# Local attentions on merged head products, scores turned ahead of the softmax, GpSimd subtracting the row maxima in the fused block

## The edit

The weights of a local attention are loaded into buffers that a later stage owns; for the inner one that happens during the full attention. The chip then forms two products per head, `qk` and `vo`, by 24 transposes and 32 matmuls (two row groups of 64 at a time): in the fused block in the first slot with an odd chunk, for the pass across in place of the plain reordering pass. Features are then x times `qk`, scores are x against them with keys on partitions, VectorE transposes the scores in 32x32 blocks from PSUM to SBUF, the softmax follows, the probabilities are transposed back and multiply the token tile itself, 32 rows at a time. The copy that takes the result out reorders it, and the output is 16 accumulating matmuls with `vo`. In the fused block GpSimd subtracts the maxima, VectorE takes them; slots are ordered anew and `fp4_rounds` is split in two. In the pass across, a step has two token blocks, each with 32 keys per group, GpSimd scales the probabilities and removes the diagonal (before, VectorE), and the separate query tile Q is gone.

```diff
+def merge_products(nc, pe, w, turned, banks, ident, merge_ps, merge_sb):
+    for s in range(MERGE_TURNS):              # 6
+        if s >= 4:
+            pe.wait_ge(merge_sb, s - 3)
+        for i in range(4):
+            n = 4 * s + i
+            raw = w["wqk"][:, n * P:(n + 1) * P] if n < 2 * HP else w["wv"][:, (n - 2 * HP) * P:(n - 2 * HP + 1) * P]
+            last = nc.tensor.transpose(banks[:, s % 4, i * P:(i + 1) * P], raw, ident[:, :])
+        last.then_inc(merge_ps, 1)
+    for s in range(MERGE_TURNS, MERGE_STEPS):  # 6 to 10
+        pe.wait_ge(merge_sb, max(s - 1, MERGE_TURNS))
+        for i in range(4):
+            at = (s - MERGE_TURNS) % 2 * 4 + i
+            for r in range(2):
+                rows = slice(64 * r, 64 * r + 64)
+                if s < MERGE_TURNS + 2:
+                    left, right = turned[rows, at, :], turned[rows, HP + at, :]
+                else:
+                    left, right = turned[rows, 2 * HP + at, :], w["wo"][rows, at, :]
+                last = nc.tensor.matmul(banks[:, s % 2 * 2 + r, i * P:(i + 1) * P], left, right, start=True, stop=True)
+        last.then_inc(merge_ps, 1)
```

The fused block, TensorE, ScalarE, GpSimd and VectorE:

```diff
             def features(t, c):
-                pe.wait_ge(t_sb, upto(t, 4, c - 5))
+                pe.wait_ge(t_sb, upto(t - 1, 4, c - 3))
+                pe.wait_ge(o_sb, upto(t - 2, 2, c // 2 - 1))
                 for i in range(4):
-                    last = nc.tensor.matmul(pt[:, c % 2, i * P:(i + 1) * P], w["wqk"][:, col:col + P], xs[:, t % 2, :],
+                    last = nc.tensor.matmul(p4[:, c, i * P:(i + 1) * P], w["qk"][:, 4 * c + i, :], xs[:, t % 3, :],
                                             start=True, stop=True)
             def scores(t):
-                for i in range(HP):
-                    for q in range(WPT):
-                        for r in range(2):
-                            last = nc.tensor.matmul(pS[lo:lo + W, r, i * W:(i + 1) * W], qT[64 * r:64 * r + 64, i, lo:lo + W],
-                                                    kT[64 * r:64 * r + 64, i, lo:lo + W], ...)
+                for q in range(WPT):
+                    lo = W * q
+                    last = nc.tensor.matmul(pS[lo:lo + W, :], xs[:, t % 3, lo:lo + W], yT[:, :, lo:lo + W], ...)
             def attend(t):
-                for i in range(HP):
-                    for r in range(2):
-                        last = nc.tensor.matmul(pO[64 * r:64 * r + 64, i // 4, (i % 4) * P:(i % 4 + 1) * P],
-                                                v[:, t % 4, col:col + HD], band[:, r * HP + i, :], start=True, stop=True)
+                for q in range(WPT):
+                    lo = W * q
+                    last = nc.tensor.matmul(p4[:, q, :], E[lo:lo + W, t, :], pT[lo:lo + W, :], start=True, stop=True)
-            def values(t):
-                ...
             def project(t, ...):
-                for i in range(HP):
-                    last = nc.tensor.matmul(y_bank, oT[:, i, :], w["wo"][:, i, :], ...)
+                for i in range(H):
+                    last = nc.tensor.matmul(y_bank, zT[:, t % 2, i, :], w["vo"][:, i, :], ...)
...
-            def make_band(t):                  # ScalarE, four copies of 32x512
-            def v_copies(t):                   # ScalarE, two copies of 128x512
-            def o_copy(t):                     # one copy of 128x1024
+            def o_copy(t, half):               # two copies of 128x1024
+                nc.scalar.copy(zT[:, t % 2, :, 2 * W * half:2 * W * half + 2 * W].rearrange("p h (w q) -> p h w q", q=W),
+                               p4[:, 2 * half:2 * half + 2, :].rearrange("p w (h q) -> p h w q", q=W)).then_inc(o_sb, 1)
...
+            def shift(t):                      # GpSimd
+                pool.wait_ge(maximal, upto(t))
+                nc.gpsimd.tensor_tensor(out=heads(z[:, :]), in0=heads(z[:, :]), in1=bcast(mx[:, :], W),
+                                        op=ALU.subtract).then_inc(shifted, 1)
...
             def maximum(t):                    # VectorE
-                nc.vector.tensor_reduce(mx..., S4, AX.X, ALU.max)
-                for r in range(2):
-                    last = nc.vector.tensor_tensor(out=z..., in0=S4[:, r], in1=bcast(mx...), op=ALU.subtract)
+                nc.vector.transpose(z[:, :], pS[:, :]).then_inc(s_T, 1)
+                nc.vector.tensor_reduce(mx[:, :], heads(z[:, :]), AX.X, ALU.max).then_inc(maximal, 1)
```

The pass across windows:

```diff
-    NS, G = NT // 2, 4; W = NWIN               # 64 keys
+    NS, G = NT // 2, 4; W, KB = W32, 2         # two blocks of 32 keys
             def scores(s):
+                for b in range(KB):
+                    for g in range(G):
+                        lo = W * g
+                        last = nc.tensor.matmul(pS[lo:lo + W, b, :], xs[:, s % 2, b, lo:lo + W], yT[:, :, lo:lo + W], ...)
             def attend(s):
+                for b in range(KB):
+                    for g in range(G):
+                        lo = W * g
+                        last = nc.tensor.matmul(p4[:, g, :], E[lo:lo + W, KB * s + b, :],
+                                                pT[lo:lo + W, b, :, :].rearrange("p h w -> p (h w)"),
+                                                start=(b == 0), stop=(b == KB - 1))
             x_transposes(0)
+            for s in range(-1, NS + 2):
+                if has(s, NS):
+                    scores(s)
+                if has(s + 1, NS):
+                    for c in range(4):
+                        features(s + 1, c)
+                if has(s + 2, NS):
+                    x_transposes(s + 2)
+                if has(s - 2, NS):
+                    project(s - 2)
+                if has(s - 1, NS):
+                    attend(s - 1)
...
 def window_stage(nc, E, weights, scratch, const):
-        reorder_pass(nc, "C_s_", [], [...] + queries)
-        across_pass(nc, E, Q, weights.w, const, prefetch=weights.feed("sa", "pf"))
+    merge_pass(nc, "C_s_", [...], weights.w, const["ident"])
+    across_pass(nc, E, weights.w, const, prefetch=weights.feed("sa", "pf"))
```

More of the change, by code:

```diff
@@ L669, in _ @@
             load_stacks(sp, scratch, stacks, stacked, 1, range(HPG), slice(0, SEQ))
+            for to, src in later:
+                sp.dma_start(to, src).then_inc(later_in, 16)
             for gi in range(2, NGRP):
@@ L1165, in attend @@
-                last.then_inc(o_ps, 1)
-            def values(t):
[L1168 to L1177, removed]
@@ L1239, in _ @@
             for t, even, odd in slots():
-                now, one, two, three = (has(t - i, NT) for i in range(4))
+                one, two, three = (has(t - i, NT) for i in range(1, 4))
                 if one:
@@ L1244, in _ @@
                 if has(odd, NCH):
-                    gates(odd)
-                if three:
-                    project(t - 3)
+                    turn_x(odd)
                 if one:
                     features(t - 1, 2)
+                if has(odd, NCH):
+                    gates(odd)
+                if one:
                     features(t - 1, 3)
-                if has(t + 1, NT):
-                    x_transpose(t + 1)
                 if has(odd, NCH):
                     ups(odd)
+                if odd == 0:
+                    merge_products(nc, pe, w, turned_w, p4, const["ident"], merge_ps, merge_sb)
+                if odd < 0 and has(t + 1, NT):
+                    x_transpose(t + 1, t - 4)
+                if one:
+                    scores(t - 1)
+                if two:
+                    attend(t - 2)
+                if three:
+                    project(t - 3, t + 1 if odd < 0 else t)
+                if odd >= 0 and has(t + 1, NT):
+                    x_transpose(t + 1, t - 3)
                 if has(even - 1, NCH):
                     turns(even - 1)
[L1257 to L1265, removed]
                     downs(even - 1)
@@ L1352, in _ @@
             for t, even, odd in slots():
-                now, one, two = (has(t - i, NT) for i in range(3))
+                one, two = has(t - 1, NT), has(t - 2, NT)
                 if one:
@@ L1356, in _ @@
                     copies(t - 1, 1)
+                if has(odd, NCH):
+                    nc.scalar.preload_act_table_set("silu_and_others")
+                    quants_T(odd)
+                if one:
+                    copies(t - 1, 2)
+                if has(odd, NCH):
+                    silu(odd)
+                    nc.scalar.preload_act_table_set("natural_log_exp_and_others")
+                if one:
+                    copies(t - 1, 3)
                 if has(odd - 1, NCH):
@@ L1361, in _ @@
                 if has(odd, NCH):
[L1362 to L1365, removed]
+                    signs_of_h(odd)
+                if odd == 0:
+                    for s in range(MERGE_STEPS):
+                        act.wait_ge(merge_ps, s + 1)
+                        nc.scalar.copy(*merge_copy(w, turned_w, p4, s)).then_inc(merge_sb, 1)
+                if two:
+                    o_copy(t - 2, 0)
```

(169 more changed lines are left out.)

359 lines of the change are left out of this document (119 added, 240 removed).

## The program it belongs to

```python
# x: (2, 2048, 128); each _L* works on _layernorm(x)
x = x + L0_attn(...)      # full attention, 16 heads of 8
x = x + L0_ffn(...)       # gated FFN on fp4-quantised activations and weights
x = x + L1_attn(...)      # the two local attentions
x = x + L1_ffn(...)       # 6 layers of rotary attention and gated FFN

# L1_attn uses this twice: 'la' inside windows of 32 tokens, 'sa' across the windows
def _mha(x, wqs, wks, wvs, pw, pb, g, b):          # wqs, wks, wvs: (16, 128, 64)
    q = einsum('mld,hdk->mhlk', x, wqs)
    k = einsum('mld,hdk->mhlk', x, wks)
    v = einsum('mld,hdv->mhlv', x, wvs)
    attn = softmax(einsum('mhqk,mhsk->mhqs', q, k) / 8)
    out = einsum('mhqs,mhsv->mhqv', attn, v) - v
    return layernorm(concat_heads(out) @ pw + pb + x, g, b)
```

## Baseline

| what | value |
|---|---|
| time, median of 3 runs | 1916.27 us (1913.84 to 1919.83) |
| span of the profiled execution, slowest core | 1899.5 us (8 cores: 1889.7 to 1899.5) |
| full attention | about 40 to 704 us |
| fused block, first fp4 work to last attention sum | about 716 to 1027 us |
| ReLU pass and reordering | 1027 to 1094 us |
| pass across windows | 1094 to 1245 us |
| busy over the whole span | PE 86%, DVE 74%, ACT 76%, POOL 32% |

### Profiler output for the unedited kernel

How to read it: one execution, slowest core, us unless ns; L and a number is a source line. 1 busy time by engine, 2 the same in 40 slices (tenths; PEclk the granted TensorE clock), 3 DMA queues, 4 the chain that set the end, 5 groups by cost and what they waited for, 6 DMA issues and landing times. The chain is left out here.

```text
span 1899.5 us, 52156 instructions; the slowest of 8 cores (1889.7 to 1899.5 us)
## 1 busy us (share of the span) xinstructions
PE 1628.8 (86%) x21213; PEld 951.9 (50%) x21213; DVE 1405.0 (74%) x2238; ACT 1441.1 (76%) x2735; POOL 611.4 (32%) x988
## 2 busy tenths in 40 slices
PE   4699999999999984688986589846999999999986
PEld 2122222222222232576775467633676777777765
DVE  5899999999999836767643535527777878878873
ACT  3289999999999983476754357724898989989986
POOL 1011111111111101122222300016777777768762
PEclk8599999999999996898998889978999999999998
DMA  7100010010000005000002210002011101010000
GB/s 199 48 1 2 2 36 2 2 36 2 2 1 2 2 1 142 6 2 2 2 2 48 56 20 2 2 20 59 2 38 25 38 24 38 24 38 25 2 2 9
DMA packets 61246, 45.85 MB, mean 24 GB/s; under 512 B 26180, under 2 KB 56328, under 8 KB 60240
## 3 DMA queue, kind: packets, MB, share of 16 engines
q1 hardware_dynamic: 59424, 41.72, 8.4%
q10 hardware_dynamic: 1584, 0.79, 0.1%
HBM read 34.31 MB, written 8.19 MB: 22 GB/s over the span
## 5 line engine op out<-in xcount | busy, mean ns | idle before, releaser
L870 DVE TENSOR_REDUCE fa_mxb<-fa_pM 128x2 f32<-128x1024 f32 x512 | 587.7, 1217 | 17.3 <-PE fa_pM L750 17.3
L858 ACT ACTIVATE fa_pexp<-fa_pS 128x512 f32<-128x512 f32 x1024 | 542.9, 597 | 35.1 <-PE fa_pS L788 20.9
L800 PE MATMUL fa_pO<-fa_pexp,A_vst 128*32 128x256 f32 x4096 | 331.3, 392 | 7.9 <-ACT fa_oS L850 5.8
L750 PE MATMUL fa_pM<-A_kst,A_qst 51*128 51x512 bf16 x1024 | 256.9, 396 | 31.0 <-DVE fa_mxb L870 19.0
L788 PE MATMUL fa_pS<-A_qst,A_kst 51*128 51x512 bf16 x1024 | 277.5, 386 | 1.7 <-ACT A_qst L838 1.7
L689 POOL CAST fa_mpart<-fa_mx 128x4 bf16<-128x4 f32 x64 | 12.4, 194 | 519.4 <-DVE fa_mx L874 519.4
L788 PEld LDWEIGHTS fa_pS<-A_qst,A_kst 51*128 51x128 bf16 x1024 | 69.1, 93 | 218.9 <-ACT fa_pexp L858 173.2
L2411 POOL TENSOR_TENSOR D_qc<-D_qc,D_qs 128x256 f32<-128x256 f32 x256 | 177.8, 727 | 2.6 <-DVE D_ss L2313 2.5
L800 PEld LDWEIGHTS fa_pO<-fa_pexp,A_vst 128*32 128x32 f32 x4096 | 84.2, 108 | 177.9 <-issue 115.7
L2038 PE MATMUL D_pj<-D_wqk,D_xs 128*128 128x512 f32 x256 | 139.0, 632 | 4.6 <-DVE D_xs L2300 2.5
L2446 POOL TENSOR_TENSOR D_qn<-D_qc,D_rn 128x512 f32<-128x512 f32 x128 | 129.5, 1043 | 0.2 <-POOL D_qc L2411 0.2
(11 more groups left out here) (297 smaller groups left out, 3299.3 us busy)
## 6 DMA issues: line engine op xcount, KB each, us to landing
stack_parts<-A_parts SPq DMA_DIRECT2D x24, 256.0 KB, 4.8
D_wqk<-L_ffn_Wqkv SPq DMA_DIRECT2D x6, 1024.0 KB, 6.3
D_wv<-L_ffn_Wqkv SPq DMA_DIRECT2D x6, 512.0 KB, 6.6
D_wo<-L_ffn_Wo SPq DMA_DIRECT2D x6, 512.0 KB, 4.0
A_qst<-stack_parts SPq DMA_DIRECT2D x12, 192.0 KB
A_kst<-stack_parts SPq DMA_DIRECT2D x12, 192.0 KB
D_w<-L_ffn_W SPq DMA_DIRECT2D x6, 341.0 KB
reorder<-Y SPq DMA_DIRECT2D x8, 128.0 KB, 1.8
```

The costliest lines, as they stand in the source:

```text
L750: last = nc.tensor.matmul(pair_bank(i)[:, r, :], qst[rows, gi % 2, jj, q0:q0 + P], kst[rows, gi % 2, jj, kb * 512:(kb + 1) * 512], start=T ...
L800: last = nc.tensor.matmul(pO[32 * j:32 * j + 32, cols], vst[:, n // NQ % 2, kt, j, :], pe_[:, kt % 2, j, cols], start=(kt == 0 and half == ...
L858: nc.scalar.activation(pe_[:, kt % 2, j, :], score_bank(place["scores", n, kt, j]), ACT.Exp, scale=float(HD0) ** -0.5).then_inc(e_sb, 1)
L870: nc.vector.tensor_reduce(mxb[:, qt, 2 * jj:2 * jj + 2, kb], pair_bank(i), AX.X, ALU.max).then_inc(max_sb, 1)
```

## Expected

The prediction took TensorE to set the pace in the pass across and be busy 30.97 of 35 us in the fused block. Terms -26 - 18 + 13 = -31 us gave 1885 us, range 1862 to 1908.

## Measured

The edit saved 2.6% of the run time.

The changed kernel takes 1866.18 us (median of 4 runs; before in the same sessions 1915.05 us), ratio 0.9742 with a 95% interval of 0.9716 to 0.9767: 49 us faster. The forecast was 1885 us, with a range of 1862 to 1908. In some executions, one of these four among them (1941.6 us), the cores of one die have a lower granted clock and the time is some per cent longer; ratios and the kernel times of the experiments leave those out.

What follows compares the result with a forecast made beforehand.

Steps and rivals of the forecast that it cites:

- The pass across windows: forecast -26 us: Pass across windows: TensorE sets the pace; step from 16.40 to 13.4 us, 24 us over eight steps, some 2 more.
- the price of the narrow matmuls: Pass across windows: four 512-column matmuls cost 1.3 us, from 0.16 us per 256-column one; scores and attention 2.5 us each.
- The strongest case against: Fused block and pass across: 32-row attention matmuls don't overlap, 0.9 instead of 0.3 us each, 80 us more; slower 0.07.
- The fused block: forecast -18 us: Fused block: 1.5 us less TensorE work per tile, 24 us over 16 tiles, of which 18 us were counted.
- The head products: forecast +13 us: Head products, about 14 us at full clock, paid twice: 5 us added in the fused block, 8 us between the passes.
- VectorE's work stays: Fused block: VectorE, busy 25.10 of 35 us, keeps its work, so 18 us were counted instead of 24.

## Afterwards

### Why the prediction was right in direction and range, and where its sum was off

The forecast was 31 us less, 1885 us; the change brought 49 us. It was the sum of three terms, and all three were mis-sized: the pass across and the head products were worth some 18 and 13 us more than forecast, the fused block some 16 us less. That the time fell into the range, near its lower end, is owed in part to these errors cancelling.

**The pass across windows: forecast -26 us, measured -44.4 us (164.5 to 120.1 us).** The main cause of the measured gain is here: TensorE sets the step of this pass and has less to do and nothing to wait for, so that the step went from 16.40 to 11.34 us, eight times 5.06 = 40 us, and 4 us at the ends. Of the 5.06 us, 1.2 were waits for ScalarE's copies of values and bands, the rest TensorE's own work. It was shown from three sides. With the new pass across alone and the old fused block, the pass was as short (118 to 121 us). With 3.45 us of matmuls added to each step, the step became 14.79 us, longer by just that. With the 5.0 us of copies that ScalarE had for its bands added where it was idle, the step stayed at 11.34 us. What the forecast had right is that TensorE's work prices this pass. What failed is the price of the narrow matmuls, a term of the step's sum: four of 512 columns were put at 1.3 us, from the 0.16 us that a 256-column one took by its share of busy time in the full attention. There they come in groups of four, and a group is 0.64 us long though the next matmul starts 0.57 us after its start, so that short groups make the price too high. Eight in a row took 1.93 us (attention, 32 rows) and 1.85 us (scores, 32 columns), not 2.5 us. Features and output came to 3.7 us each, not 4.0. With the transposes (0.2, not 0.4 us) that makes the step 2.1 us shorter than the 13.4 us forecast, 16 us over the pass.

The strongest case against, that attention matmuls on 32 rows wouldn't overlap, didn't come about: eight of 512 columns in 1.93 us are 0.24 us each, where each alone was put at 0.9 us, as two of 512 columns over the whole array took 1.88 us before the change. The Trainium skill, page "TensorEngine Tiling (Array Packing)", section Tiling Modes, lists four independent 32x128 tiles beside four of 128x32; by that rule both kinds should cost the same, and the trace agrees, 1.93 beside 1.85 us.

**The fused block: forecast -18 us for less TensorE work, measured -2.3 us with everything in it.** The step that failed is the reading that TensorE, busy 31 of 35 us, sets the pace, so that its saved work comes back as time; and a term for the clock was missing. The 31 us were read on a core whose clock was granted at 0.90 in that stretch. At full clock TensorE was busy 26.09 of 32.50 us, from the gate matmuls of one chunk of two tiles to those of the next, and 24.61 after: 1.5 us less for two tiles, where the forecast had 1.5 us for each. A chunk of the fp4 FFN goes round through all engines (gates, products, scales and rounding on VectorE, transposes, down matmuls, sum, next gates), and each engine has its attention work in order in between. With half of the output matmuls left out, 3.7 us of TensorE work less, a round with one fall of the clock took 31.76 instead of 32.48 us, and over all rounds nothing was gained.

At full clock the change did shorten the round, from 32.50 to 30.90 us. In most rounds the clock took that back: it fell to its half level for 3.4 us just where the feature matmuls run, these took 3.50 instead of 1.95 us, and the round 32.48 us. Before the change the same fall cost almost nothing (32.50 us without, 32.77 with), because TensorE waited for VectorE later in the round, 2.72 us without the fall and 1.10 with it. What brought the falls of the changed kernel were the row maxima, whose subtraction it gives to GpSimd: put back on VectorE, which then is the busiest engine of the round (25.63 of 30.65 us), it made the block 7.6 us shorter (300.9 us against 308.5). Of that, 0.25 us a round are the longer way over GpSimd; the larger part is that the clock no longer fell. So the change as a whole contains a part that costs, and the fused block would have gained some 10 us without it.

**The head products: forecast +13 us (5 in the fused block, 8 between the passes), measured under 1.** Put at 14 us, they took about 9.7 us in either place. In the fused block they lie in TensorE's wait for the first quantised products, 9.70 us before, of which 0.27 us is left; the matmuls behind them came at most 0.6 us later. Between the passes the gap stayed at 19.1 us: the products take 11.6 us, loads before took 11.4 us. The forecast set them on top of the loads, but they run beside them. By the trace the new loads, 1.0 MB instead of 1.5, issued by 1081.2 us and landing in about 3 us, are through some 3 us before the products; that the gap would be shorter without the products follows from this but was not tried.

**VectorE in the fused block: "VectorE's work stays".** This was right: it was busy 23.8 us of a round before and 22.9 to 24.4 after.

Left open: which part of the change shortened the round at full clock (TensorE has 1.5 us less, ScalarE 4.8 us less, and the order of the slots is new), and the 1.1 us by which the first ReLU pass is longer. In the last tiles of the fused block, where the FFN is through, eight outputs follow one another in 76.1 us after and 83.4 before (cores 5 and 4), but the first comes 6.0 instead of 1.2 us behind the last gate matmuls, and the ReLU pass starts 10.1 instead of 8.1 us behind the last, so that 0.4 us is left of it.

### What to carry to other kernels

Read an engine's waits in the stage before its share: a pass whose engine never waits repays each microsecond taken from it (3.45 us added cost 3.45 us), while a loop through several engines repaid 0.7 of 3.7 us taken from TensorE, and on average none, as the clock fell longer. When a stage doesn't react to a change, compare its rounds at the same granted clock: here 32.50 us had become 30.90, and a fall of the clock hid it. Before a small operation is moved to a less loaded engine, see whether the path to the next wait runs through it: a detour of 0.4 us cost 0.25 us a round, and 1.6 us more in each round in which the clock fell with it. And take the price of a matmul from a long group, from its start to the start of what follows, not from the busy time of short groups.

### What the runs showed that was not expected

- With the row maxima subtracted on GpSimd the clock fell to 1.2 GHz two to four times on each core between 805 and 997 us, behind a recurring wait of 3.25 us; with the subtraction on VectorE, and a wait of 2.90 us, it fell on none. Not every wait of 3.25 us was followed by a fall.
- The same fall of 3.4 us cost a round 1.6 us after the change and at most 0.3 us before, where TensorE had a later wait that became shorter by it.
- The same eight ScalarE copies cost 46 us in one place of the list and 4 us in another, with 5.0 us per step in both. An estimated 29 of the 46 us are the longer path; the rest goes with a lower clock.
- In some stretches of dense matmuls the granted clock stood at 0.81 on two to eight cores, and the pass across then took 140.6 instead of 124.2 us in the same execution.
